# Six experts: every row through all of them, or rows routed to their own

## What was changed

C1a and C1b become three parts.

1. One pass over the 13 steps, ahead by two: TensorE's body of step j first does the graph layer of step j + 2, then the rank sums of step j, then the router of step j + 1. DVE works out each row's top two experts, its gates and its place among the rows of that expert. GpSimd scatters each normalized row twice into DRAM (`zs`, by expert), 8 indirect DMAs of 125 rows a step. Expert weights are loaded meanwhile.
2. When all counts are known, a short exchange between DVE and TensorE works out which expert each tile of 256 rows belongs to (54 tiles cover every split of 12500 routed rows), GpSimd pads the experts' ends with zero rows, and the tiles run: load, transpose, three layers, store to `ys`. The expert's number is read from SBUF into a register; DVE copies that expert's first two weights and biases into fixed places, TensorE indexes the third.
3. When all tiles are stored, GpSimd gathers two result rows per row (100 indirect DMAs of 125 rows), DVE adds them with their gates, and the state is stored.

Core of the diff (the new body of each engine):

```diff
+TILE = 256
+CAP = TILE * ((N + 2 * TILE - 1) // TILE)
+NX = (2 * N + NEXP1 * (TILE - 1)) // TILE
+XRING = 4
+YRING = 3
...
         @block.sync
+            for s in range(2):
+                load_xn1(0, s)
+                load_x2(0, s)
+            load("exp_up", (bexp1, a["L1_ffn_expert_b3"]), *[expert(0, e) for e in range(NEXP1)])
+            sp.wait_ge(routing_cleared, 7)
+            for j in range(NP):
+                wait(sp, c1_dve.done("h", j))
+                for s in range(slots_of(j + 1)):
+                    load_xn1(j + 1, s)
+                for n in range(2 * j, min(2 * j + 2, 2 * NEXP1)):
+                    dst, source = expert(1 + n // NEXP1, n % NEXP1)
+                    sp.dma_start(dst, source).then_inc(weights_loaded["exp_rest"], 16)
+                wait(sp, c1_dve.done("xa", j))
+                for s in range(slots_of(j + 1)):
+                    load_x2(j + 1, s)
...
+            def load_tile(t):
+                at = sp.value_load(in_of[0:1, t:t + 1], min_val=0, max_val=NEXP1 * CAP_TILES - 1)
+                sp.dma_start(XB[t % XRING].rearrange("p u n -> p (u n)").rearrange("p (t n) -> p t n", t=1),
+                             by_tile(zs_d)[:, bass.ds(at, 1), :]).then_inc(tile_loaded[t % XRING], 16)
+            wait(sp, route("in_of"))
+            for t in range(XRING):
+                load_tile(t)
+            for b in range(-2, NX + 1):
+                t = b + 2
+                if t + XRING < NX:
+                    wait(sp, x_pe.done("turn", t))
+                    load_tile(t + XRING)
+                t = b - 1
+                if t >= 0:
+                    wait(sp, x_dve.done("y", t))
+                    sp.dma_start(by_tile(ys_d)[:, t, :], YB[t % XRING].rearrange("p u n -> p (u n)"))\
+                        .then_inc(y_stored[t % XRING], 16)
...
         @block.gpsimd
+            for j in range(NP):
+                wait(pool, c1_dve.done("index", j))
+                hold(pool)
+                for n in range(2 * slots_of(j)):
+                    for k in range(2):
+                        nc.gpsimd.indirect_dma_start(
+                            out=zs_d, out_offset=bass.IndirectOffsetOnAxis(ap=POS[:, 4 * j + n, k:k + 1], axis=0),
+                            in_=ZR[j % 2][n // 2][:, n % 2, :], in_offset=None).then_inc(z_scattered[j % 2], 16)
...
+            for q in range(XRING):
+                pool.wait_ge(y_stored[q], 16 * ((NX - q + XRING - 1) // XRING))
+            pool.wait_ge(y_placed, 2 * NEXP1 + 2)
+            for j in range(NC):
+                if j >= YRING:
+                    pool.wait_ge(gate_added, 4 * (j - YRING + 1))
+                    hold(pool)
+                for t in range(2):
+                    for k in range(2):
+                        nc.gpsimd.indirect_dma_start(
+                            out=GY[j % YRING][:, t, k, :], out_offset=None, in_=ys_d,
+                            in_offset=bass.IndirectOffsetOnAxis(ap=Y_AT[:, 2 * j + t, k:k + 1], axis=0))\
+                            .then_inc(y_gathered[j % YRING], 16)
...
         @block.vector
+            def body_c1(j):
+                def made(stage, ins, n=j):
+                    ins.then_inc(*c1_dve.add(stage, n))
+                    wait(dve, c1_dve.done(stage, n))
...
+                    made("lmax", nc.vector.tensor_reduce(LM4[:, 0:n], lg, AX.X, ALU.max))
+                    made("lsub", nc.vector.tensor_tensor(lg, lg, wide(LM4[:, 0:n], NEXP1), ALU.subtract))
...
+            for b in range(-2, NX + 1):
+                t = b + 2
+                if t < NX:
+                    e = of_tile[t] = dve.value_load(exp_of[0:1, t:t + 1], min_val=0, max_val=NEXP1 - 1)
+                    take_weights(t, 0)
+                    if t >= XRING:
+                        wait(dve, x_act.done("b", t - XRING))
+                    nc.vector.tensor_copy(BIAS[:, t % XRING], biases[:, :, bass.ds(e, 1), :])\
+                        .then_inc(*x_dve.add("bias", t))
+                if 0 <= b + 1 < NX:
+                    take_weights(b + 1, 1)
+                t = b - 1
+                if t >= 0:
+                    wait(dve, x_pe.done("c", t))
+                    if t >= XRING:
+                        wait(dve, (y_stored[t % XRING], 16 * (t // XRING)))
+                    nc.vector.tensor_copy(YB[t % XRING], PSUMS[t % 2][:, :].rearrange("p (u n) -> p u n", u=2))\
+                        .then_inc(*x_dve.add("y", t))
...
         @block.tensor
+            def body_c1(j):
+                if j + 2 < NP:
+                    wait(pe, c1_dve.done("h", j + 2))
+                    for s in range(slots_of(j + 2)):
+                        ins = turn_tok(pfeat(PA[s]), KT[s])
+                    ins.then_inc(*c1_pe.add("hT", j + 2))
+                    wait(pe, c1_act.done("hT", j + 2))
+                    for s in range(slots_of(j + 2)):
+                        ins = tokens(ptok(PB[s]), FT[s], w1_gnn)
+                    ins.then_inc(*c1_pe.add("gnn", j + 2))
+                if j >= 0:
+                    wait(pe, c1_dve.done("pair", j))
...
+                if 0 <= j + 1 < NP:
+                    wait(pe, c1_dve.done("z", j + 1))
+                    for s in range(slots_of(j + 1)):
+                        ins = turn_tok(pfeat(PA[s]), ZR[(j + 1) % 2][s])
+                    ins.then_inc(*c1_pe.add("zT", j + 1))
...
+            for b in range(-2, NX + 1):
...
+                t = b + 1
+                if 0 <= t < NX:
+                    s = t % 2
+                    wait(pe, x_act.done("turn", t))
+                    wait(pe, x_dve.done("w0", t))
+                    if t >= 2:
+                        wait(pe, x_act.done("a", t - 2))
+                    layer(PB[s], WX[0][s], XT[s]).then_inc(*x_pe.add("a", t))
...
+                t = b - 1
+                if t >= 0:
+                    s = t % 2
+                    e = expert_of(t)
+                    wait(pe, x_act.done("b", t))
...
+                    for u in range(2):
+                        nc.tensor.matmul(y[:, u, :], chosen[:, t:t + 1].to_broadcast([NEXP1, 128]), bexp1,
+                                         start=(u == 0), stop=False, skip_group_check=True)
+                    for k in range(2):
+                        for u in range(2):
+                            ins = nc.tensor.matmul(y[:, u, :], H2[s][:, k, 128 * u:128 * u + 128],
+                                                   w1_exp[2][:, bass.ds(e, 1), k, :]
+                                                   .rearrange("p u n -> p (u n)"),
+                                                   start=False, stop=(k == 1), skip_group_check=True)
+                    ins.then_inc(*x_pe.add("c", t))
```

More of the change, by code:

```diff
@@ L80 @@
                dve=ahead("att", "bo", *LN, "z") + ["out", "b2"]),
[L81 to L88, removed]
 }
-PHASES = ["A0", "B0"] + [x for n in range(LAYERS) for x in (f"A1.{n}", f"B1.{n}")] + ["C1a", "C1b"]
+PHASES = ["A0", "B0"] + [x for n in range(LAYERS) for x in (f"A1.{n}", f"B1.{n}")]
 LEAD = 4
@@ new lines, in build, with four @@
+        shift = carve(NEXP1, T)
+        ONE, PROD = (carve(64, T).rearrange("p (t k e) -> p t k e", t=4, k=2) for _ in range(2))
+        PAIR, AT, P8 = (carve(32, T).rearrange("p (t e) -> p t e", t=4) for _ in range(3))
+        ACC, CAPS, ADD = (carve(8, T) for _ in range(3))
+        ZR = [QT, [tok(W0[:, 1024:2048].rearrange("p (s n) -> p s n", s=2), s) for s in range(2)]]
+        def four(x):
+            return x[:, :, :].rearrange("p s t -> p (s t)")
+        LG4, MX4, IX4, STAT4, MV4 = (x[:, :, :, :].rearrange("p s t e -> p (s t) e") for x in (LG, MX, IX, STAT, MV))
@@ new lines, in build @@
+        LM4, GD4, GA4, RV4, RY4, RT4 = (four(x) for x in (LM, GD, GA, RV, RY, RT))
+        pad_from, pad_at = (carve(2 * NEXP1).rearrange("p (h e) -> p h e", h=2) for _ in range(2))
+        pad_rows = carve(2 * NEXP1).bitcast(U32).rearrange("p (h e) -> p h e", h=2)
+        tilesT, beganT, endedT = (carve(1, 8) for _ in range(3))
+        ended, began, chosen = (carve(NX, NEXP1) for _ in range(3))
+        exp_row, real, tile_in = (carve(NX, 1) for _ in range(3))
+        exp_of, in_of = (carve(NX, 1).bitcast(I32) for _ in range(2))
@@ new lines, in build, with halves @@
+        BIAS = carve(4 * XRING).rearrange("p (q m u b) -> p q m u b", q=XRING, m=2, u=1)
+        WX = [[part(W0, 1024 * m + 512 * s, 2, D) for s in range(2)] for m in range(2)]
+        zero_rows = rows[:, 0, 0:D]
+        def halves(name):
+            return [work[name][:, s, :].rearrange("p (k n) -> p k n", k=2) for s in range(2)]
+        XB, YB = halves("XC") + halves("ZT"), halves("KT") + halves("TM")
+        XT, H1, H2 = halves("FT"), halves("QF"), halves("QT")
+        GY = [HT[0:T, :, :, :].rearrange("p s b n -> p (s b n)")[:, 4 * D * q:4 * D * (q + 1)]
+              .rearrange("p (t k n) -> p t k n", t=2, k=2) for q in range(YRING)]
@@ L466, in build, with route @@
```

(172 more changed lines are left out.)

383 lines of the change are left out of this document (214 added, 169 removed).

## The program it belongs to

```python
x = x + L1_gnn(xn, src, dst, deg_isqrt, weight) + L1_mix(xn)   # gnn: norm * (xn + sum over edges) @ weight
f = layernorm(x)
rh = relu(f @ router_w1 + router_b1)                            # 256 -> 128
p = softmax(rh @ router_w2 + router_b2)                         # 128 -> 6 experts
top_w, top_i = top_k(p, 2)
g = softmax(top_w)
h1 = relu(f @ expert_w1[e] + expert_b1[e])                      # for e in 0..5, 256 -> 256
h2 = relu(h1 @ expert_w2[e] + expert_b2[e])
y  = h2 @ expert_w3[e] + expert_b3[e]
x = x + g[0] * y[top_i[0]] + g[1] * y[top_i[1]]
```

## The kernel as it stood

| | |
|---|---|
| median of 3 executions | 7300.62 us (7300.02 to 7302.93) |
| profiled execution | 7302.49 us |
| its span | 7300.7 us |
| TensorE matmul busy | 5866.8 us, 80% |
| VectorE (DVE) busy | 3438.4 us, 47% |
| ScalarE (ACT) busy | 1497.0 us, 21% |
| GpSimd (POOL) busy | 3497.6 us, 48% |
| mean granted TensorE clock | 0.925 |

### Profiler output for the unedited kernel

How to read it: one execution, slowest core, us unless ns; L and a number is a source line. 1 busy time by engine, 2 the same in 40 slices (tenths; PEclk the granted TensorE clock), 3 DMA queues, 4 the chain that set the end, 5 groups by cost and what they waited for, 6 DMA issues and landing times. The chain is left out here.

```text
span 7300.7 us, 98092 instructions
## 1 busy us (share of the span) xinstructions
PE 5866.8 (80%) x27387; PEld 4899.0 (67%) x27387; DVE 3438.4 (47%) x10495; ACT 1497.0 (21%) x3524; POOL 3497.6 (48%) x3844
## 2 busy tenths in 40 slices
PE   0366762049999999978998899889988999599999
PEld 0255651027777777767887788778877888478887
DVE  8766662024444444365347444654456443333322
ACT  0011110001111111133224211331124111033333
POOL 0645557777777777788870455025520555000000
PEclk9977886559999999999999999999999999799999
DMA  1122120033333334411000322122220224200000
GB/s 36 43 78 67 59 63 13 1 90 93 96 95 95 96 96 95 58 36 34 18 29 28 88 81 80 42 61 82 81 61 34 81 80 77 80 28 6 8 8 7
DMA packets 285977, 420.80 MB, mean 58 GB/s; under 512 B 86188, under 2 KB 226734, under 8 KB 285742
## 3 DMA queue, kind: packets, MB, share of 16 engines
q0 software_dynamic: 134960, 235.20, 13.2%
q1 hardware_dynamic: 150782, 182.85, 7.8%
HBM read 344.01 MB, written 73.80 MB: 57 GB/s over the span
## 5 line engine op out<-in xcount | busy, mean ns | idle before, releaser
L834 POOL DMA_INDIRECT sb_rows<-scratch_xn,sb_row_of x1760 | 1691.9, 961 | 1837.1 <-PE bank L1941 1166.1
L827 POOL DMA_INDIRECT scratch_sorted<-sb_FREE x1564 | 1593.9, 1019 | 875.9 <-issue 368.0
L881 ACT ACTIVATE sb_HT<-bank,sb_cols 128x250 f32<-128x250 f32 x1900 | 786.6, 465 | 2670.7 <-PE bank L1906 1561.8
L1906 PE MATMUL bank<-sb_work_FT,sb_W 128*128 128x250 f32 x4800 | 1123.1, 386 | 65.6 <-ACT sb_work_QF L881 53.6
L1906 PEld LDWEIGHTS bank<-sb_work_FT,sb_W 128*128 128x128 f32 x4800 | 930.4, 196 | 205.1 <-ACT sb_work_QF L881 62.3
L1895 PE MATMUL bank<-sb_W,sb_HT 128*125 128x256 f32 x4400 | 979.1, 380 | 0.7 <-ACT sb_HT L881 0.7
L1895 PEld LDWEIGHTS bank<-sb_W,sb_HT 128*125 128x125 f32 x4400 | 826.8, 188 | 125.5 <-ACT sb_HT L881 1.1
L1956 PE MATMUL bank<-sb_rows,sb_work_TM 128*125 128x257 f32 x1760 | 504.9, 409 | 403.3 <-DMA sb_rows<-scratch_xn,sb_row_of 401.9
L1956 PEld LDWEIGHTS bank<-sb_rows,sb_work_TM 128*125 128x125 f32 x1760 | 319.4, 195 | 498.8 <-issue 364.6
L1456 DVE TENSOR_TENSOR sb_FREE<-sb_FREE,bank 125x257 f32 x440 | 186.0, 423 | 801.6 <-PE bank L1941 801.6
L1895 PE MATMUL bank<-sb_W,sb_work_FT 128*125 128x256 f32 x2400 | 553.4, 390 | 3.9 <-ACT sb_work_FT L881 3.7
(11 more groups left out here) (275 smaller groups left out, 6925.1 us busy)
## 6 DMA issues: line engine op xcount, KB each, us to landing
sb_rows<-scratch_xn,sb_row_of POOLq DMA_INDIRECT x1760
scratch_sorted<-sb_FREE POOLq DMA_INDIRECT x1564, 2.1
scratch_qT<-sb_work_QF SPq DMA_DIRECT2D x100, 250.0 KB
sb_work_QF<-scratch_qT SPq DMA_DIRECT2D x100, 250.0 KB
sb_work_XC<-in_x SPq DMA_DIRECT2D x50, 250.0 KB
sb_work_ZT<-scratch_xn SPq DMA_DIRECT2D x50, 250.0 KB
sb_W<-in_L_mix_W SPq DMA_DIRECT2D x9, 1024.0 KB
scratch_xn<-sb_work_ZT SPq DMA_DIRECT2D x25, 250.0 KB
```

The lines of the kernel that those rows point to most:

```text
L827: nc.gpsimd.indirect_dma_start(out=sorted_d[e], out_offset=bass.IndirectOffsetOnAxis(ap=pos[e][0:n, c:c + 1], axis=0), in_=rec[e][0:n, 2 * ...
L834: nc.gpsimd.indirect_dma_start(out=rows[:, t % RING, 0:D], out_offset=None, in_=table, in_offset=bass.IndirectOffsetOnAxis(ap=row_of[:, t: ...
L881: return nc.scalar.activation(dst, source, func, **k)
L1906: ins = nc.tensor.matmul(dst[:, b, :], w[:, k0 + k, 128 * (b0 + b):128 * (b0 + b) + 128], source[:, k, :], start=(n == 0), stop=(n == 2 * ...
```

## On the chip

New time over old: 0.9696, so faster.

The changed kernel takes 7078.09 us (median of 8, 7072.78 to 7082.74) where the kernel before took 7300.32 us beside it: a ratio of 0.9696, 95% interval 0.9685 to 0.9706, 222 us less. The forecast was 7102 us.

A forecast was written before the change was run, and what follows sets the result against it. One serial chain, led by DVE, then the exchange, TensorE tiles and GpSimd gathers: 315 + 25 + 400 + 128 = 868 us replaces 1067 us, 199 us less, giving 7102 us, between 7030 and 7190.

The forecast's parts named there:

- The main cause: Old expert pass: TensorE sets the pace, busy 805 of 831 us, running every row through all six experts, 790 us.
- two terms: New last stages: the routing pass, forecast at 315 us, and the 54 tiles, forecast at 400 us.
- one was 35 us too small: Last stage: 100 gathers on GpSimd and the last store, forecast at 128 us.
- routing pass: First new stage: DVE's small and wide operations pace 13 steps of about 22 us, loads and scatters fitting beside, 315 us.
- exchange of counts: Second new stage: exchange of counts, pads and first tile load, about 25 us.
- 54 tiles: Third new stage: TensorE takes 7.2 us a tile, DVE's copies and ACT hidden under it, 400 us with fill.
- gathers and last store: Fourth new stage: 100 GpSimd gathers at 0.94 us plus 0.25 us handover, then the last store, 128 us.
- the 0.2 us added for reading the expert's number: In each tile: an allowance of 0.2 us for reading the expert's number, within the 7.2 us.
- The forecast's strongest way to the other side: Shared DMA stretches a routing step to 30 us (+105), register reads add 2 us a tile (+108): 7315 us; slower 0.06.

## Review

### Why the prediction was right, and where its terms were off

The main cause stands: the old expert pass is bound by TensorE, and routing takes the layers of four experts in six out of it. In that pass TensorE was busy 870 of 905 us; with four experts left out of the kernel before, and no routing, it took 6809.2 us, 488 us less. The sorting, the exchange and the way back give 269 us of that back, and 222 us remain.

That the sum came within 24 us of the measured time (7102 us forecast, 7078 us measured) is in part luck: two terms were 62 us too large together and one was 35 us too small, and the cost of the routing pass came from a loop that the forecast did not have.

By stage, what was forecast and what came, in the span from 6234 us on:

| | forecast | measured |
|---|---|---|
| routing pass | 315 us | 279 us |
| exchange of counts | 25 us | 25 us |
| 54 tiles | 400 us | 374 us |
| gathers and last store | 128 us | 163 us |
| sum | 868 us | 841 us |

- Tiles bound by TensorE: right. It is busy 373 of 374 us. With 64 tiles instead of 54 the kernel took 72 us more, and without the two matmuls per tile that add the last layer's bias 70 us less. The term was too large by 26 us. A tile was put at 7.2 us and takes 6.87: the 0.65 us for its transposes overlap the work beside them in part (they move the next layer by 0.44 us), and the 0.2 us added for reading the expert's number, for which there was no row, are not there (without the bias matmuls the third layer follows with no gap). The bias matmuls, put at 1.0 us, cost 1.25 us with their gaps. The fill was put at 11 us and is some 3.
- The routing pass put down to DVE's own operations, with the scatters hidden beside them: this step failed, although its time came out only 36 us too high. A step was taken as 22 us of DVE work, and the parts named for it, 33 operations at 0.26 us and 24 at 0.2 to 0.5 us, add up to 13 to 21 us only. DVE is busy 188 of 279 us. A step takes 19 us on average, and what ends last in it is a loop: eight scatters at 1.18 + 0.30 us, a landing of 3.7 to 7.4 us, and DVE's write into the buffer that they free. With a third buffer for the rows that GpSimd scatters, DVE's waits of 38 us for scatters were gone and the kernel took 7061 us, 17 us less (the pass itself 22 us less). The next limit was not DVE's work alone either: the rank sums stand behind the graph layer on TensorE, and DVE then waited 16 us for them.
- The landing of a scatter had no term in the forecast, since it was taken to run beside the work. A transfer that fits beside the work in time can still close a loop through the buffer that it reads.
- The exchange of counts came out as forecast, 25 us, but no row stood behind that number.
- Gathers at 0.94 us each: right that GpSimd paces the last stage alone, too small by 35 us. They take 1.19 us for 125 rows. With 128 rows they take 0.95 us, and the kernel took 7059 us. The gathers of the kernel before, from which the price was read, had 128 rows. The handover from one to the next was put at 0.25 us and is 0.30; the kernel before has two such gathers 1.25 us apart (6210.35 and 6211.60 us), which leaves 0.31. Mean duration and handover, 1.215 + 0.30 us instead of 0.94 + 0.25, make 32 of the 35 us.
- The forecast's strongest way to the other side was a routing step stretched to 30 us by transfers that share the DMA, and 2 us of register reading for each tile. Neither came in that size: a step takes 19 us, and reading the expert's number left no gap on TensorE. A small part of the first may be there, as the landing in the loop took 5.7 to 7.4 us while expert weights were loaded, and 3.7 to 4.1 us near the end of the pass; no run separates it. What could have undone much of the gain was named nowhere: the order of the routing pass on TensorE. With the router's part ahead of the graph layer the kernel took 7204.8 us, 127 us more, since DVE's next step begins with the graph layer's result.

The Trainium skill's page "Perfetto Trace Analysis", in the part on a DMA issued by GpSimd, says that the profiler's end of such an instruction is when its descriptors are written, and not when the data is there. This trace agrees: a gather is busy for 1.19 us on GpSimd and lands a median of 4.2 us after its issue. So both are terms: the 1.19 us is a rate, and the landing is a latency that counts wherever a buffer waits for it.

The Trainium skill's page "DMA: Bandwidth & Descriptors", in the section "Why a DMA increments its semaphore by 16 and not by 1", says that a transfer is split over the largest number of engines up to 16 that divides the slowest dimension of both its sides. By that rule, as an estimate, 125 rows go over 5 engines and 128 rows over 16. Over how many either went, no row here shows. What the rows show is that the gathers of 125 rows left 12800 packets in the software queue and those of 128 rows 4800 for slightly more bytes, with a landing of 4.2 and 3.7 us.

```profile
q0 software_dynamic: 12800, 12.92, 31.4%
```

```profile
q0 software_dynamic: 4800, 13.11, 30.1%
```

The columns are packets, MB and the share of 16 engines' time, in the last stage of the changed kernel and then of the one with 128 rows.

### What to carry to other kernels

Routing rows to experts removes work in proportion, but the pass that sorts them, the exchange and the way back are serial stages in which TensorE waits: here leaving out 488 us of expert layers cost 269 us for the routing. Price each new stage by its slowest loop, not by its busiest engine, and follow every buffer from its last reader back to its next writer, transfers included. An instruction's price read from the trace holds for its shape: 125 rows and 128 rows are two prices.

### What had not been expected of the hardware

- An indirect DMA on GpSimd takes 1.18 to 1.19 us for 125 rows of 1 KB and 0.95 us for 128, with 0.30 us to the next one in either case; packets were 128 for a gather of 125 rows and 48 for one of 128.
- TensorE's granted clock was low in the stages where it waited often: a mean of 0.71 in the routing pass, between its levels of 1.2 GHz (0.5) and 2.4 GHz (1), with 177 of 279 us busy in pieces; 0.50 in the exchange, where it is busy 1.4 of 25 us; 0.99 in the tiles, where it is busy 373 of 374 us. The graph layer's 16 records take 5.4 to 6.3 us in the routing pass, with the third buffer or without it, and 16 records of the same shape 3.45 us in the old expert pass; so work on TensorE that sits inside a serial chain costs more than the same rows of a busy stage say.
- Two short matmuls over 6 rows amid those over 128 cost more than their own time: the weight loads stand idle for 0.33 us ahead of them and again behind them, and both gaps went when the matmuls went, 1.25 us of a tile's 6.87 in all. The kernel before has the gap behind its own matmuls over 6 rows as well. Addressing an expert's weights by a register left no gap.
